# A one-hot of 128 columns made by ScalarE (Square, then Relu) instead of VectorE (is_equal)

**Profiler page.** The page is one execution under the profiler, slowest core; times in us unless marked ns, Lnnn a source line. Parts: engine busy times, 40 slices in busy tenths (PEclk is TensorE's granted clock), DMA queues, the critical chain, the costliest instruction groups (busy, mean ns, idle before and its releaser), DMA issues. The chain is left out here.

```text
span 2470.2 us, 36803 instructions
## 1 busy us (share of the span) xinstructions
PE 1971.1 (80%) x8918; PEld 1521.6 (62%) x8918; DVE 1676.8 (68%) x7426; ACT 1351.9 (55%) x3867; POOL 1871.3 (76%) x1965
## 2 busy tenths in 40 slices
PE   3899200999999974999999936999898989898986
PEld 1222100777777763777777734888676767676765
DVE  4999411777777762666666627998686868676863
ACT  0000231777677662444444418988676767676862
POOL 7777777777777777777777777777777777777777
PEclk9999555555555555555555558999999989898988
DMA  6422895455555552474444334443333334242310
GB/s 133 136 55 52 292 401 200 113 152 145 150 154 144 150 152 70 116 220 124 117 116 117 104 85 124 127 126 100 102 100 101 110 92 117 85 124 78 86 36 21
DMA packets 236365, 310.48 MB, mean 126 GB/s; under 512 B 120838, under 2 KB 164158, under 8 KB 236152
## 3 DMA queue, kind: packets, MB, share of 16 engines
q1 hardware_dynamic: 134304, 194.36, 24.4%
q0 software_dynamic: 62560, 61.63, 12.3%
q10 hardware_dynamic: 39288, 52.13, 6.3%
HBM read 194.03 MB, written 116.62 MB: 126 GB/s over the span
## 5 line engine op out<-in xcount | busy, mean ns | idle before, releaser
L609 POOL DMA_INDIRECT out_dram<-xdrow,sidx_i x391 | 383.0, 979 | 119.1 <-issue 117.9
L605 POOL DMA_INDIRECT Y<-hop,slots_i x391 | 370.8, 948 | 119.1 <-issue 118.8
L605 POOL DMA_INDIRECT XS<-xaug_d,src_i x391 | 368.9, 944 | 119.2 <-issue 116.1
L605 POOL DMA_INDIRECT XS<-hop,slots_i x391 | 368.9, 943 | 119.2 <-issue 114.9
L605 POOL DMA_INDIRECT xdrow<-in_x_dram,dst_i x359 | 347.1, 967 | 109.4 <-issue 109.4
L710 PEld LDWEIGHTS ps<-w,S 65*128 65x128 f32 x1564 | 384.0, 329 | 0.8 <-DVE S L1317 0.7
L710 PE MATMUL ps<-w,S 65*128 65x64 f32 x1564 | 380.9, 422 | 0.2 <-DVE S L1317 0.2
L1317 DVE TENSOR_TENSOR_SCAN S<-kp,S,ps 64x512 f32<-64x512 bf16 x194 | 245.0, 1263 | 180.8 <-PE ps L801 180.8
L963 ACT ACTIVATE h<-XD,shift,rstd 128x64 f32<-128x64 f32 x784 | 278.7, 428 | 0.0
L710 PE MATMUL ps<-f_xn,r 128*128 128x192 f32 (+1 forms) x782 | 258.6, 412 | 5.0 <-DVE t L1417 3.5
L710 PE MATMUL ps<-w_pair,dT 128*128 128x128 f32 x784 | 239.5, 461 | 0.0
(11 more groups left out here) (242 smaller groups left out, 4051.1 us busy)
## 6 DMA issues: line engine op xcount, KB each, us to landing
xaug_d<-xa ACTq DMA_DIRECT2D x48, 520.0 KB, 11.3
XD<-in_x_dram SPq DMA_DIRECT2D x48, 512.0 KB, 5.3
hop<-zb SPq DMA_DIRECT2D x48, 512.0 KB
out_dram<-XD SPq DMA_DIRECT2D x48, 512.0 KB, 5.4
masks<-masks_d SPq DMA_DIRECT2D x24, 1024.0 KB
xl<-in_x_dram ACTq DMA_DIRECT2D x36, 512.0 KB, 9.7
xsrc_d<-XS SPq DMA_DIRECT2D x24, 520.0 KB, 5.5
XSb<-xsrc_d SPq DMA_DIRECT2D x24, 520.0 KB
```

The source lines that it names most:

```text
L605: pool.indirect_dma_start(dest, None, table, bass.IndirectOffsetOnAxis(ap=index.bitcast(U32), axis=0)).then_inc(done, 16)
L609: pool.indirect_dma_start(table, bass.IndirectOffsetOnAxis(ap=index.bitcast(U32), axis=0), source, None, bounds_check=N - 1, oob_is_err=Fa ...
```

**Old kernel.**

| | before |
|---|---|
| median of three | 2472.17 us (2471.78 to 2472.38) |
| profiled execution, its span | 2472.02 us, 2470.2 us |
| GpSimd busy | 1871.3 us (76%), 1965 instructions |
| TensorE matmul, VectorE, ScalarE busy | 1971.1, 1676.8, 1351.9 us |
| from 150 to 250 us: PE, VectorE, ScalarE, GpSimd busy | 97.29, 99.40, 0.00, 76.22 us |
| from 150 to 250 us: granted clock of TensorE, DMA share | 1.00, 0.21 |
| from 330 to 400 us: PE, VectorE, ScalarE, GpSimd busy | 3.76, 6.16, 18.08, 52.93 us |
| from 330 to 400 us: granted clock of TensorE, DMA share | 0.50, 0.90 |

**Task.**

```python
edge_index = jnp.stack([src, dst])
h = jnp.maximum(_layernorm(x, axis=-1), 0.0)
x = x + _L0_gnn_ref(h, edge_index, W1, b1, W2, b2)      # two hops: segment_sum(h[src] @ W, dst) + b
h = jnp.maximum(_layernorm(x, axis=-1), 0.0)
x = x + _L1_gnn_ref(h, edge_attr_64, edge_index, ...)   # mean, min, max, std over each destination's edges
```

**Change tried.** VectorE keeps only the comparison of 784 columns. ScalarE makes `hot_lo` in two instructions per tile: the square of the distance of each position from the edge's row number, and Relu(1 - square), which is 1 where the distance is zero and 0 elsewhere. The square of a tile goes to one of two buffers, `far_lo`, and is made ahead of the Relu of the tile before it. TensorE waits for both halves.

```diff
+        far_lo = [a4(f"far_lo{n}", [P, P], F16) for n in range(2)]
...
+        s_far, s_lo = sem("distances_ready"), sem("hot_lo_ready")
...
             for t in range(COUNTED):
                 pe.wait_ge(s_hot, t + 1)
+                pe.wait_ge(s_lo, t + 1)
                 p = rows_of(t // TILES)
...
             A(two_col[:, 1:2], one_col[:, :], ACT.Sqrt, bias=eps_col[:, :], scale=0.0).then_inc(s_ac, 1)
+
+
+            act.wait_ge(s_keys, 2)
+            for t in range(COUNTED + 1):
+                if t < COUNTED:
+                    g, k = divmod(t, TILES)
+                    p = rows_of(g)
+                    need(act, s_lo, t - 1)
+                    A(far_lo[t % 2][0:p, :], iota_hi[0:p, 0:P], ACT.Square, bias=lo_t[0:p, k, g:g + 1], scale=-1.0).then_inc(
+                        s_far, 1)
+                if t >= 1:
+                    p = rows_of((t - 1) // TILES)
+                    act.wait_ge(s_far, t)
+                    need(act, s_counted, t - TILES)
+                    A(hot_lo[(t - 1) % TILES][0:p, :], far_lo[(t - 1) % 2][0:p, :], ACT.Relu, bias=one_col[0:p, :],
+                      scale=-1.0).then_inc(s_lo, 1)
...
                 need(dve, s_counted, t + 1 - TILES)
-                V.tensor_scalar(hot_lo[k][0:p, :], iota_hi[0:p, 0:P], lo_t[0:p, k, g:g + 1], None, ALU.is_equal)
                 V.tensor_scalar(hot_hi[k][0:p, :], iota_hi[0:p, :], hi_t[0:p, k, g:g + 1], None, ALU.is_equal).then_inc(
                     s_hot, 1)
```

**Estimate beforehand.** GpSimd's indirect DMAs were taken as the bound. Start at 77.5 us, 391 tiles of 0.72 us and 8 us of tables put the stores 109 us later; less 6 us slack and 10 us sharing, 93 us: 2565 us, range 2530 to 2610.

**Outcome.** The changed kernel takes 2571.51 us (median of four, 2569.25 to 2572.23) against 2472.11 us: a ratio of 1.04, interval 1.0387 to 1.0412, so 99.4 us slower. Of all their runs one, of VectorE's half alone, was in a slower state (2570.78 us at a granted clock of 0.697, where its nine others took 2475.0 to 2476.14 us at 0.705 to 0.706), and its ratio leaves it out. The profiled execution of after has a span of 2570.5 us, 100.3 us more than before. All of it can be found ahead of one instruction.

The account below looks back on a forecast made before the run.

Parts of the forecast that it names:

- GpSimd bounds the kernel, and the count acts only through the first source gather: Whole kernel: GpSimd issues indirect DMAs without pause; the count matters only because the gather at 411.88 us needs all augmented rows stored.
- A shorter count is worth nothing: Count stage: with 5.9 us of slack at its far end, making it shorter gains nothing.
- ScalarE starts late: Start of the count: ScalarE's instructions start only behind its 18 load issues, at 77.5 us; VectorE began at 41.5 us.
- The pace: Count: a Square's issue plus a Relu's full time, 0.655 to 0.783 us a tile, say 0.72, against about 0.53 before.
- The tail: End of the count: about 8 us of tables, so stores begin at 367 us in place of 257.8 us.
- the slack: Between last store seen (406.03 us) and first source gather (411.88 us): 5.9 us, taken as 6 us off the loss.
- the store phase: Stores after the count: an estimated 10 us off, no longer sharing the DMA engines with the early gathers.
- The strongest way to no loss: Count: ScalarE overlaps pairs to 0.45 us a tile or less, slack takes up the rest, time stays at 2472 us.

Follow-up runs that it names:

- VectorE's half alone: Against the kernel before, VectorE makes only the 784-wide comparison, nobody makes the narrow one, hot_lo is filled once with the identity: 2475.7 us, ratio 1.0013.

**Why the prediction was right.**

The forecast was 2565 us, in a range of 2530 to 2610, with slower at 0.95; measured were 2571.5 us. The main cause of the loss is that ScalarE makes the narrow one-hot later and more slowly than VectorE did, in a stage that had next to no slack: the first source gather, on which everything later rests, moved from 411.88 to 512.22 us, and the time rose by 99.4 us. With ScalarE's wait on its own Relu taken out (four distance buffers) the kernel took 2520.3 us, with its late start taken out (early loads issued by SyncE) 2542.5 us, with both 2492.4 us; the kernel before took 2472.1 to 2472.6 us.

**GpSimd bounds the kernel, and the count acts only through the first source gather: right.** In the kernel before, no wait of GpSimd was longer than 0.7 us; in the changed one it has one, of 71.5 us, ahead of that gather. The span behind that gather was 2058.2 to 2058.3 us in the kernel before, the changed one and the three variants just named.

**A shorter count is worth nothing: right.** With the narrow one-hot left out altogether the count ended 67 us sooner than before, and the kernel took 2475.7 against 2472.6 us. GpSimd's early gathers, which ended near 412 us before and 416 us there, were the later of the two conditions. So the change had nothing to win, however fast ScalarE had been; it could only lose.

**ScalarE starts late: right.** It was to start at 77.5 us, behind the issue of 18 loads, and started at 76.9; VectorE had started at 41.5. With the loads issued by SyncE it started at 41.4 us, and the count ended 36.2 us sooner.

**The pace: right in its mechanism, and in its size with some luck.** The forecast was 0.72 us a tile, since each Square waits for the Relu issued just before it; measured were 0.727 over the whole count ((360.5 - 76.9) / 390, from the first Square to the last). It is a chain of 0.30 us from Square to Relu and 0.42 us from Relu to the next Square, which needs the buffer that this Relu reads. The forecast took its two terms from rows of other activations, with 0.655 and 0.783 us as bounds; that their middle came so near is luck in part, as either bound would have moved the sum by 25 us. The wait itself, taken for 0.1 us a tile before it was removed, was worth 0.14: freed of it both instructions start 0.29 us apart. The Trainium skill, "ScalarE: Activation LUTs", section "What ACT_TABLE_LOAD costs", puts an activation with a per-partition bias at 280 ns plus 0.833 ns a column, and lets neighbours overlap by about 93 ns; worked out for 128 columns, as an estimate, that is 387 ns alone and 294 ns in a row. The trace agrees: one lasted 384 to 403 ns in the changed kernel, and with four buffers the starts lay 0.29 us apart. The Trainium skill, "ScalarE: Activation LUTs", section "Rules for kernel authors", advises VectorE and not ScalarE for a Relu or a multiplication. The times of this kernel point the same way, with 242 ns for the one comparison on VectorE against 590 ns at best for the two activations.

**The tail, the slack and the store phase: small misses that add up.** The stores were to begin at 367 us and began at 370.3: the start was 0.6 us earlier, the 391 tiles took 284.5 us to the end of the last Relu in place of 281.5, and the work behind them 8.9 us in place of 8. The store phase (from the first slot columns to the last store seen) was to be 10 us shorter, an estimate that was worked out from no row, and was 6.9 us shorter (148.2 to 141.3 us). The slack was put at 6 us and was 5.3, as GpSimd starts 0.6 us after the last store is seen. Together that is 7 us of the 7.3 by which the gather moved more than the 93 us forecast; in the median the forecast was 6.5 us low. The account of the 100.3 us by which the gather moved, from timelines of both: 35.5 us later start; 76.8 us more between start and table (285.2 against 208.4 us); 0.2 us more in the table work; 6.9 us less in the store phase; 5.3 us of slack used up.

That the store phase is shorter because it shares the DMA engines with the early gathers for less of its time was argued in the forecast. The runs fit it without isolating it: it took 141.3 us where the gathers ended 70 us into it (the changed kernel), 142.1 us with four buffers (96 us into it), 146.4 us with the loads moved (123 us into it), and 148.2 to 148.7 us in the kernel before and with both edits, where the gathers lasted through it.

The strongest way to no loss, ScalarE overlapping its pairs down to 0.45 us a tile, was out of reach: with ScalarE's wait on its own Relu taken out a tile still took 0.59 us.

**What to carry to other kernels.**

Before work is moved off a busy engine, look for the condition that is met last at the place where the stage hands over; here a third of the stage (67 of 208 us) could vanish without a gain, while by the profile all but the first 5.3 us of a delay are a loss. An engine that looks idle in the busy shares may still be held by its own program (here 18 load issues), so read from the timeline when it is free and not only how busy it is. In a chain of two instructions on one engine, two buffers can mean a wait on each round, 0.14 us of 0.73 here: count which instruction freed the buffer, and how long ago.

**What the runs showed of the hardware.**

The early gathers fell into step with VectorE. While the count runs, a gather took 1,145 ns in the changed kernel and 947 ns before (medians; a row gives the least, the median and the longest, the first and last start). The view of one tile's instructions, the changed kernel from 80 to 360 us:

```profile
L607 POOL DMA_INDIRECT xdrow<-in_x_dram,dst_i x197: 940/1145/1153, 80.2 to 359.1; - x197
```

and the kernel before from 80 to 250 us:

```profile
L605 POOL DMA_INDIRECT xdrow<-in_x_dram,dst_i x133: 940/947/1070, 80.1 to 249.2; - x133
```

VectorE does less in the changed kernel, yet the gathers are slower. The timeline of the changed kernel gives the reason that I take to be likely:

```profile
160.23 1.15 POOL L607 DMA_INDIRECT xdrow<-in_x_dram,dst_i  x1 [0.30 <-issue]
161.68 1.15 POOL L607 DMA_INDIRECT xdrow<-in_x_dram,dst_i  x1 [0.30 <-issue]
163.13 1.15 POOL L607 DMA_INDIRECT xdrow<-in_x_dram,dst_i  x1 [0.30 <-issue]
```

The gathers start every 1.45 us, which is twice the 0.725 us of a tile in that stretch, each 0.13 us behind the start of a wide comparison of VectorE (at 160.10, 161.55 and 163.00 us); with four distance buffers, at 0.59 us a tile, the median was 944 ns. The Trainium skill, "SBUF — State Buffer", section "Who interferes with whom", says that a VectorE instruction in a two-port mode and a GpSimd instruction shut each other out for a whole instruction, and that this starves the DMAs which GpSimd issues. The rhythm fits that, but no run here separates it from other reasons, and by itself it doesn't tell why the gathers were hardly slowed before, when VectorE was busy nearly all the time. It cost the changed kernel nothing: its early gathers ended 29 us later than before and still left GpSimd 71.5 us to wait for the stores. In a kernel whose gathers are the later condition it would show: with VectorE's half of the change alone a gather took 1,028 ns in the count (median, from 80 to 180 us), the gathers ended 4.1 us later than before, and the kernel took 3.1 us more.
